# An order of its own for SyncE's loads, another split of the lookups and a separate bias step in a DLRM tower

### What does this kernel compute?

```python
e = jnp.stack([tbl_0[ids[:, 0]], ..., tbl_25[ids[:, 25]]], axis=1)
combined = jnp.concatenate([dense_features[:, None, :], e], axis=1)      # 512 x 27 x 128
interactions = jnp.einsum('bnd,bmd->bnm', combined, combined)
z = jnp.concatenate([dense_features, interactions[:, _TRIU_I, _TRIU_J]], axis=1)
h = jnp.concatenate([z, dense_features], axis=1)
h = jnp.maximum(h @ W_top1 + b_top1, 0.0)      # 607 -> 512
h = jnp.maximum(h @ W_top2 + b_top2, 0.0)      # 512 -> 256
y = h @ W_top3                                 # 256 -> 1
```

### What does the change do?

SyncE gets a list of its own and issues every load (ScalarE issued those of lookup 0 before). The lookups are split 5/3/4 over the stages instead of 4/4/4, so lookup 4 serves all four tiles and one gather falls away (67). The bias product of layer 2 for the last tile is a step of its own, earlier in TensorE's list. The lists of the three engines are new throughout; of these only the beginnings are shown here.

```diff
-LOOKUP_FROM = [0] * 4 + [1] * 4 + [2] * 4
+LOOKUP_FROM = [0] * 5 + [1] * 3 + [2] * 4
...
 PE_ORDER = """
-    lookup 0 0:5; turn 0 0; lookup 0 5:8; turn 0 1; lookup 1 0:3; turn 0 2; lookup 1 3:8; lookup 2 0:6; turn 0
-    3; lookup 2 6:8; lookup 3 0:8; lookup 4 0:2; turn 0 4; lookup 4 2:8; dense1 0 0 4; turn 0 5; turn 1 0;
+    lookup 0 0:2; turn 0 0; lookup 0 2:8; lookup 1 0:5; turn 0 1; lookup 1 5:8; lookup 2 0:3; turn 0 2; lookup 2
+    3:8; lookup 3 0:5; turn 0 3; lookup 3 5:8; lookup 4 0:4; turn 0 4; lookup 4 4:7; turn 0 5; lookup 4 7;
...
+    0; layer2 2 1; gram 3 1 1; dense1 3 0 2; place 3 0 1; bias2 3; place 3 1 2; dense1 3 2 4; layer1 3 0 2;
...
 ACT_ORDER = """
-    distance 0 6; cast 0 0; distance 0 7; cast 0 1; distance 1 6; onehot 0 6; cast 1 0; onehot 0 7; cast 1 1;
-    distance 1 7; onehot 1 6; copy lookup 0; cast 2 0; cast 2 1; copy turn 0 0; onehot 1 7; distance 2 6; copy
-    turn 0 1; onehot 2 6; distance 2 7; onehot 2 7; cast 3 0; copy lookup 1; copy turn 0 2; cast 3 1; distance 3
+    distance 0 6; onehot 0 6; cast 0 0; cast 0 1; distance 0 7; onehot 0 7; cast 1 0; cast 1 1; copy turn 0 0;
+    cast 2 0; distance 1 6; copy lookup 0; distance 1 7; onehot 1 6; distance 2 6:8; onehot 1 7; onehot 2 6;
+    cast 2 1; distance 3 6; copy lookup 1; cast 3 0; onehot 2 7; copy turn 0 1; distance 3 7; cast 3 1; distance
...
+SP_ORDER = """
+    ids; rid; table 0; id; table 1; w1d; dn; table 2; table 3; sm; table 4; table 5; table 6; table 7; mask;
+    w1p; table 8; w2; table 9; table 10; table 11
+"""
...
         @block.sync
         def _(sp):
-            sp.dma_start(ids_sb[:, :, :], ids).then_inc(ids_loaded, 16)
-            sp.dma_start(row_ids_sb[:, :], row_ids).then_inc(row_ids_loaded, 16)
-            sp.dma_start(ident_sb[:, :], ident).then_inc(ident_loaded, 16)
-            sp.dma_start(dense_sb[:, :, :], dense).then_inc(dense_loaded, 16)
-            for u in range(1, TABLE_BUFS):
-                load_lookup(sp, u)
-            sp.dma_start(mask_sb[:, :], mask).then_inc(mask_loaded, 16)
-            sp.dma_start(b2_sb[:, :], b2.to_broadcast([P, H2])).then_inc(small_loaded, 16)
-            sp.dma_start(w3_sb[:, :], w3.to_broadcast([P, H2])).then_inc(small_loaded, 16)
-            for u in range(TABLE_BUFS, EARLY_LOOKUPS + 1):
-                load_lookup(sp, u)
-            sp.dma_start(w1d_sb[:, :, :], w1_dense).then_inc(w1d_loaded, 16)
-            sp.dma_start(w1p_sb[:, :, :], w1_pairs).then_inc(w1p_loaded, 16)
-            sp.dma_start(w2_sb[:, :, :], w2).then_inc(w2_loaded, 16)
-            for u in range(EARLY_LOOKUPS + 1, LOOKUPS):
-                load_lookup(sp, u)
...
+            run("sp", {"ids": load_ids, "rid": load_row_ids, "id": load_ident, "dn": load_dense, "mask": load_mask,
+                       "sm": load_small, "w1d": load_w1_dense, "w1p": load_w1_pairs, "w2": load_w2,
+                       "table": load_lookup})
...
+            def bias2(tile):
+
+                pe.wait_ge(small_loaded, 32)
+                pe.wait_ge(y_done, tile)
+                nc.tensor.matmul(h2_ps[:, :], ones_sb[:, :], b2_sb[0:1, :], start=True, stop=False)
+
             def layer2(tile, part):
                 if part == 0:
                     if tile == 0:
                         pe.wait_ge(w2_loaded, 16)
-                        pe.wait_ge(small_loaded, 32)
-                    else:
+                    elif tile < TILES - 1:
 
                         pe.wait_ge(y_done, tile)
-                    if tile == TILES - 1:
-                        nc.tensor.matmul(h2_ps[:, :], ones_sb[:, :], b2_sb[0:1, :], start=True, stop=False)
-
                     pe.wait_ge(h1_copied, tile + 1)
...
-            load_lookup(act, 0)
```

More of the change, by code:

```diff
@@ L200 @@
 PE_ORDER = """
-    lookup 0 0:5; turn 0 0; lookup 0 5:8; turn 0 1; lookup 1 0:3; turn 0 2; lookup 1 3:8; lookup 2 0:6; turn 0
-    3; lookup 2 6:8; lookup 3 0:8; lookup 4 0:2; turn 0 4; lookup 4 2:8; dense1 0 0 4; turn 0 5; turn 1 0;
-    lookup 5 0:8; lookup 6 0:5; gram 0 0 0; lookup 6 5:9; gram 0 0 1; lookup 6 9; turn 1 1; lookup 7 0:3; gram 0
-    1 0; gram 0 1 1; turn 1 2; lookup 7 3:9; turn 1 3; lookup 7 9; place 0 0 2; turn 1 4; lookup 8 0:3; layer1 0
-    0 4; lookup 8 3:9; gram 1 0 0; turn1 0 0 4; gram 1 0 1; lookup 8 9; lookup 9 0:4; turn 2 0; turn 2 1; lookup
@@ L206 @@
[L206 to L210, removed]
@@ L211 @@
-    3 0 2; layer1 3 2 4; turn1 3 0 2; turn1 3 2 4; layer2 3 0; layer2 3 1
+    lookup 0 0:2; turn 0 0; lookup 0 2:8; lookup 1 0:5; turn 0 1; lookup 1 5:8; lookup 2 0:3; turn 0 2; lookup 2
+    3:8; lookup 3 0:5; turn 0 3; lookup 3 5:8; lookup 4 0:4; turn 0 4; lookup 4 4:7; turn 0 5; lookup 4 7;
+    dense1 0 0 4; lookup 5 0; turn 1 0; lookup 5 1:3; gram 0 0 0; lookup 5 3:5; gram 0 0 1; lookup 5 5:8; lookup
+    6 0:3; turn 1 1; lookup 6 3:5; gram 0 1 0; gram 0 1 1; lookup 6 5:10; lookup 7 0:3; place 0 0 2; turn 1 2;
@@ new lines @@
+    lookup 7 3:10; layer1 0 0 4; turn 1 3; lookup 8 0:2; turn 1 4; lookup 8 2:8; turn 2 0; turn1 0 0 4; lookup 8
+    8; gram 1 0 0; lookup 8 9; gram 1 0 1; dense1 1 0 4; gram 1 1 0; lookup 9 0:5; layer2 0 0; lookup 9 5:8;
+    layer2 0 1; turn 2 1; lookup 9 8:10; lookup 10 0; gram 1 1 1; lookup 10 1:5; turn 2 2; lookup 10 5:7; place
+    1 0 2; lookup 10 7:9; layer1 1 0 4; lookup 10 9; lookup 11 0:3; turn 2 3; lookup 11 3:10; turn1 1 0 4; gram
+    2 0 0; layer2 1 0; layer2 1 1; gram 2 0 1; gram 2 1 0; gram 2 1 1; turn 3 0; dense1 2 0 4; place 2 0 2; turn
@@ L212 @@
+    3 1; turn 3 2; layer1 2 0 4; turn 3 3; turn 3 4; turn1 2 0 4; gram 3 0 0; gram 3 0 1; gram 3 1 0; layer2 2
+    0; layer2 2 1; gram 3 1 1; dense1 3 0 2; place 3 0 1; bias2 3; place 3 1 2; dense1 3 2 4; layer1 3 0 2;
+    layer1 3 2 4; turn1 3 0 2; turn1 3 2 4; layer2 3 0; layer2 3 1
 """
 ACT_ORDER = """
-    distance 0 6; cast 0 0; distance 0 7; cast 0 1; distance 1 6; onehot 0 6; cast 1 0; onehot 0 7; cast 1 1;
-    distance 1 7; onehot 1 6; copy lookup 0; cast 2 0; cast 2 1; copy turn 0 0; onehot 1 7; distance 2 6; copy
@@ L227 @@
-    copy turn 3 3; place 2 0 2; turned1 2 0 4; place 3 0 1; place 3 1 2; relu1 3 0 2; turned1 3 0 2
+    distance 0 6; onehot 0 6; cast 0 0; cast 0 1; distance 0 7; onehot 0 7; cast 1 0; cast 1 1; copy turn 0 0;
+    cast 2 0; distance 1 6; copy lookup 0; distance 1 7; onehot 1 6; distance 2 6:8; onehot 1 7; onehot 2 6;
+    cast 2 1; distance 3 6; copy lookup 1; cast 3 0; onehot 2 7; copy turn 0 1; distance 3 7; cast 3 1; distance
+    4 6; onehot 3 6; copy lookup 2; distance 4 7; copy turn 0 2; cast 4 0; onehot 3 7; cast 4 1; cast 5 0;
@@ new lines @@
+    distance 5 6; onehot 4 6; copy lookup 3; onehot 4 7; copy turn 0 3; cast 5 1; copy turn 0 4; copy turn 0 5;
+    cast 6 0; copy lookup 4; twin 0; cast 6 1; onehot 5 6; distance 5 7; onehot 5 7; distance 6 8:10; onehot 6
+    8; copy lookup 5; cast 7 0; distance 7 8; cast 7 1; onehot 6 9; onehot 7 8; copy turn 1 1; distance 7 9;
+    distance 8 8; copy lookup 6; onehot 7 9; cast 8 0; onehot 8 8; distance 8 9; place 0 0 2; cast 8 1; copy
+    lookup 7; onehot 8 9; distance 9 8; onehot 9 8; cast 9 0; copy turn 1 3; twin 1; cast 9 1; turned1 0 0 4;
@@ L228 @@
+    twin 2; cast 10 0; distance 9 9; copy lookup 8; cast 10 1; distance 10 8; onehot 9 9; onehot 10 8; copy turn
+    2 1; cast 11 0; copy lookup 9; distance 10 9; distance 11 8; onehot 10 9; cast 11 1; distance 11 9; place 1
+    0 2; onehot 11 8:10; copy lookup 10; copy turn 2 3; copy lookup 11; turned1 1 0 4; twin 3; place 2 0 2; copy
+    turn 3 1; copy turn 3 3; turned1 2 0 4; place 3 0 1; place 3 1 2; relu1 3 0 2; turned1 3 0 2
 """
 DVE_ORDER = """
-    onehot 0 0:4; low 0 0; low 0 1; onehot 0 4:6; onehot 1 0:5; low 1 0; low 1 1; onehot 1 5; onehot 2 0:3; low
@@ L232 @@
[L232 to L240, removed]
+    onehot 0 0:3; low 0 0; onehot 0 3:6; onehot 1 0; low 0 1; low 1 0; onehot 1 1:6; low 1 1; onehot 2 0; low 2
@@ new lines @@
+    0; onehot 2 1:6; low 2 1; onehot 3 0:6; low 3 0; onehot 4 0; low 3 1; dense; onehot 4 1:3; low 4 0; onehot 4
+    3; low 4 1; onehot 4 4; low 5 0; onehot 4 5; onehot 5 0:6; onehot 6 0:4; low 5 1; onehot 6 4; copy turn 1 0;
+    onehot 6 5:8; low 6 0; low 6 1; onehot 7 0; merge 0 0; low 7 0; onehot 7 1:3; merge 0 1; low 7 1; onehot 7
+    3:8; low 8 0; place 0 0 2; onehot 8 0; low 8 1; onehot 8 1:4; copy turn 1 2; onehot 8 4:8; relu1 0 0 4; copy
+    turn 1 4; copy turn 2 0; onehot 9 0; low 9 0; onehot 9 1:4; low 9 1; onehot 9 4; merge 1 0; onehot 9 5:8;
@@ new lines @@
+    low 10 0; low 10 1; onehot 10 0:7; merge 1 1; onehot 10 7; onehot 11 0; place 1 0 2; onehot 11 1:3; low 11
+    0; low 11 1; onehot 11 3:5; relu1 1 0 4; onehot 11 5:8; copy turn 2 2; layer3 0; merge 2 0; merge 2 1; place
+    2 0 2; copy turn 3 2; copy turn 3 0; relu1 2 0 4; copy turn 3 4; layer3 1; merge 3 0; layer3 2; merge 3 1;
+    place 3 0 1; place 3 1 2; relu1 3 2 4; turned1 3 2 4; layer3 3
+"""
+SP_ORDER = """
```

(40 more changed lines are left out.)

### What did one profiled run look like?

The page is one execution under the profiler, slowest core; times in us unless marked ns, Lnnn a source line. Parts: engine busy times, 40 slices in busy tenths (PEclk is TensorE's granted clock), DMA queues, the critical chain, the costliest instruction groups (busy, mean ns, idle before and its releaser), DMA issues.

```text
span 185.5 us, 3872 instructions
## 1 busy us (share of the span) xinstructions
PE 103.4 (56%) x1580; PEld 77.9 (42%) x1580; DVE 86.8 (47%) x261; ACT 65.3 (35%) x123; POOL 64.9 (35%) x72
## 2 busy tenths in 40 slices
PE   7564193800000000004700878999899999989994
PEld 2243171500000000003500666988598768865773
DVE  2696380000000000006201999999999997464341
ACT  0880343100000000007002899977926754321020
POOL 0677777777777777777400000000000000000000
PEclk9999579675555555555765589999999999999999
DMA  4985239942122112212100067351450000000000
GB/s 71 348 242 176 57 81 350 321 134 57 44 57 57 49 50 57 55 44 58 46 0 0 9 176 199 116 167 32 146 170 4 0 4 0 4 7 4 4 0 0
DMA packets 10334, 15.73 MB, mean 85 GB/s; under 512 B 2514, under 2 KB 6414, under 8 KB 10318
## 3 DMA queue, kind: packets, MB, share of 16 engines
q1 hardware_dynamic: 7593, 10.39, 18.3%
q0 software_dynamic: 2176, 4.46, 8.7%
q10 hardware_dynamic: 549, 0.64, 1.2%
HBM read 15.49 MB, written 0.00 MB: 84 GB/s over the span
## 4 chain that ended last, share of the span: by engine, by line
another core or an unknown queue 42%; PE 34%; ACT 11%; DVE 5%; issue 3%; DMA 3%; ACTq 0%; DVEq 0%
PE turn_ps L508 7%; PE turn_ps L509 6%; PE h_ps L573 5%; PE gram_ps L528 5%; PE h_ps L603 4%; ACT high_sb L668 3%; DMA lookup_ids_sb<-in_lookup_ids 3%; ACT feats L639 2%; ACT onehot_sb L683 2%; PE turn_ps L493 2%; DVE onehot_sb L740 2%; ACT onehot_sb L690 2%; PE h_ps L560 2%; PE place_ps L545 1%
## 5 line engine op out<-in xcount | busy, mean ns | idle before, releaser
L462 POOL DMA_INDIRECT rows_sb<-in_tbl,ids_sb x68 | 64.7, 951 | 25.2 <-issue 20.4
L508 PE MATMUL turn_ps<-onehot_sb,high_sb 128*128 128x256 f32 (+2 forms) x108 | 41.6, 398 | 21.4 <-DVE onehot_sb L740 11.0
L740 DVE TENSOR_SCALAR_CACHE_REDUCE onehot_sb<-lookup_ids_sb,row_ids_sb 128x256 fp32r<-128x256 int16 (+2 forms) x84 | 45.7, 591 | 8.8 <-remote 4.9
L749 DVE TENSOR_TENSOR low_sb<-table_sb,high_sb 128x512 fp32r<-128x512 f32 (+2 forms) x24 | 16.3, 684 | 70.5 <-issue 58.2
L493 PE MATMUL turn_ps<-ident_sb,rows_sb 128*128 128x128 f32 x68 | 11.8, 291 | 54.9 <-ACT feats L635 50.2
L668 ACT CAST high_sb<-table_sb 128x512 fp32r<-128x512 f32 (+2 forms) x24 | 14.6, 618 | 69.2 <-remote 63.9
L509 PE MATMUL turn_ps<-onehot_sb,low_sb 128*128 128x256 f32 (+2 forms) x108 | 38.6, 370 | 0.0
L508 PEld LDWEIGHTS turn_ps<-onehot_sb,high_sb 128*128 128x128 f32 x108 | 22.5, 209 | 26.1 <-DVE onehot_sb L740 11.9
L493 PEld LDWEIGHTS turn_ps<-ident_sb,rows_sb 128*128 128x128 f32 x68 | 8.3, 148 | 58.9 <-ACT feats L635 51.6
L509 PEld LDWEIGHTS turn_ps<-onehot_sb,low_sb 128*128 128x128 f32 x108 | 23.0, 213 | 2.0 <-issue 0.2
L639 ACT COPY feats<-turn_ps 128x512 f32<-128x512 f32 (+2 forms) x12 | 12.2, 1013 | 12.2 <-PE turn_ps L493 7.0
(11 more groups left out here) (50 smaller groups left out, 68.5 us busy)
## 6 DMA issues: line engine op xcount, KB each, us to landing
table_sb<-in_tbl SPq DMA_DIRECT2D x11, 256.0 KB, 4.1
table_sb<-in_tbl SPq DMA_DIRECT2D x6, 320.0 KB
lookup_ids_sb<-in_lookup_ids SPq DMA_DIRECT2D x11, 128.0 KB, 3.8
rows_sb<-in_tbl,ids_sb POOLq DMA_INDIRECT x68
table_sb<-in_tbl SPq DMA_DIRECT2D x5, 192.0 KB
w1p_sb<-in_w_pairs SPq DMA_DIRECT2D x1, 768.0 KB
w1d_sb<-in_w_dense SPq DMA_DIRECT2D x1, 512.0 KB
w_sb<-in_w SPq DMA_DIRECT2D x1, 512.0 KB
```

Of the source, the lines that this page charges most:

```text
L462: pool.indirect_dma_start(out=rows_sb[:, GATHERS.index((tile, slot)), :], out_offset=None, in_=tables[f], in_offset=bass.IndirectOffsetOnAxis(
L508: nc.tensor.matmul(bank, high_sb[0:rows, u % 2, c, :], picked, start=c == 0, stop=False)
L740: nc.vector.tensor_scalar(onehots(u, [c])[:, 0, :], lookup_ids_sb[:, u % TABLE_BUFS, LOOKUP_FROM[u] * P:B], row_ids_sb[:, row:row + 1], No ...
L749: last = nc.vector.tensor_tensor(low_sb[:, u % 2, first:end, :], table_sb[:, at, first:end, :], high_sb[:, u % 2, first:end, :].bitcast(FP ...
```

### What were the times without the change?

| | before |
|---|---|
| median of 3 runs | 185.7 us |
| the profiled execution: time, span | 187.31 us, 185.5 us |
| mean granted TensorE clock | 0.798 |
| busy: PE, DVE, ACT, POOL | 103.4, 86.8, 65.3, 64.9 us |
| VectorE busy in 34 to 84 us | 0.00 us |
| share of the chain that ended last put down to "another core or an unknown queue" | 42% |
| queue of the loads (q1), queue of the gathers (q0) | 10.39 MB, 4.46 MB |

### What was expected?

Two stages were to set the time: ScalarE's long waits, then a full VectorE (102 to 150 us). 185.7 - 1.25 + 0.8 - 0.3 gave about 185 us; a modest weight on the weights' traffic made it 183, range 158 to 193.

### What happened to the run time?

Change in run time: +1.9%.

| | before | after |
|---|---|---|
| median of 10 runs | 186.26 us (185.52 to 187.21) | 190.25 us (188.59 to 191.6) |
| after over before | | 1.0192, 95% interval 1.0149 to 1.0234 |
| profiled execution: span | 185.5 us | 188.2 us |
| first gather starts, last one ends | 5.23, 90.32 us | 2.74, 87.18 us |
| ScalarE's last long wait ends | 100.94 us | 96.95 us |

The change makes the kernel slower by 1.9%. (The profiled executions lie 2.7 us apart, the medians 4.0 us.)

What follows compares the result with a forecast made beforehand.

Steps and rivals of the forecast that it cites:

- one gather less: GpSimd issues 68 gathers at 1.25 us each; one fewer gives 1.25 us if the standstill ends with the gathers.
- wider one-hots: Lookup 4 on 512 columns instead of 384: six VectorE one-hots of 0.74 instead of 0.61 us, costing 0.8 us.
- an earlier bias product: Layer 2's bias product issued earlier in the tail: gives 0.3 us at most.
- by the sum little changes: Whole kernel: 185.7 - 1.25 + 0.8 - 0.3, about 185 us.
- the standstill: First stage: ScalarE waits 51.19 us for lookup 3's first half, 12.74 us for lookup 4's; TensorE and VectorE hang on those casts.
- The standstill ends with the gathers: Condition on GpSimd's gathers, issued until 90.3 us: if it holds, one gather fewer gives 1.25 us.
- The weights' traffic delays the casts: At 26 to 34 us (305 GB/s, w1 and w2 included): later weights may return part of 63.9 us; modest weight.
- The split: Lookups 5/3/4: one gather fewer gives 1.25 us, lookup 4's wider one-hots cost VectorE 0.8 us.
- Table 0 later by 1 us, swallowed: At the kernel's start: table 0 is asked for about 1 us later, which the standstill swallows.
- The way to the other side: Last long wait one lookup earlier leaves one more behind it, about 6 us of VectorE: 191 us; slower overall 0.33.

Runs made afterwards that it cites:

- halves apart: Changed kernel with only five of TensorE's pair-product halves moved, in tiles 1 and 3: 189.12 us, 1.0123 of the kernel before.
- old order at the end: Changed kernel with tile 1's pair-product halves moved apart and the three engines' old lists behind lookup 11: 186.2 us, 0.9976 of the kernel before.

### Why was the prediction wrong?

**The main cause: the new order of steps in the lists of TensorE, ScalarE and VectorE, which my sum didn't price.** I forecast 183 us, and about 185 by the sum of one gather less (-1.25), wider one-hots (+0.8) and an earlier bias product (-0.3). The measured median is 190.25 us against 186.26, a ratio of 1.0192 (1.0149 to 1.0234): slower where I had forecast faster, though inside my wide range of 158 to 193. With the old lists put back (and the bias step, which belongs to them) the changed kernel takes 184.56 us, 0.9886 of the kernel before. So the lists cost 3.1%, or 5.7 us. The other parts give 1.1%, where my sum had 0.4%: the load order, which I had put at nothing, gives 0.8% alone. The step that failed is "by the sum little changes": it had three terms, none of them for some hundred and seventy steps of TensorE in a new order, though I had said myself that the engines are full behind the standstill (VectorE 47.34 of 48 us, TensorE 31.28 of 36).

**Where the lists lose.** In the profiled executions the last wait of the standstill ends at 100.94 us before and at 96.95 after; from there to the end 84.6 us become 91.3. The stretch from the last wait to TensorE's last lookup matmul takes 59.9 us in the changed kernel and 55.3 with the old lists, and what follows 31.4 against 29.9: about three quarters of the loss lies in the first stretch. Of TensorE's idle time in this stage, that inside or ahead of the pair products' matmuls with no releaser shown is 1.3 us before, 4.9 us in the changed kernel and 1.0 us with the old lists. (A tile's pair product is four runs of 64 small matmuls, called halves here, since VectorE merges two at a time.) The longest gap, 2.47 us, lies between two matmuls of one half, where the program has no wait; behind it the granted clock fell to half, 1.2 GHz, for 3.4 us, so that the window of 137 to 144 us has a mean of 0.76 against 1.00 with the old lists, by my estimate a loss of 0.24 x 7 = 1.7 us. VectorE, which masks and merges the products, then idles 10.8 us for them instead of 5.1. With tile 1's halves moved apart, and tile 3's in another order, the kernel took 1.0123 of the time before; with tile 1's moved apart and the old order behind the last lookup it took 186.2 us, 0.9976, with 2.1 us idle at the pair products and 4.1 us of VectorE waiting for them. That is 4.0 of the 5.7 us (1.0192 - 0.9976 of 186.3 us). In its profiled execution the part behind TensorE's last lookup matmul is back to 29.8 us, and the part ahead of it still takes 58.0 us instead of 55.3. So what is left, 1.7 us by the medians, lies in the lists ahead of that point; which steps, no run separates. One candidate is that in the new order a chunk of lookup 3 and a group of four transposes are left to TensorE behind the last wait.

**The gaps go with packets of the instruction queue, not with the halves standing together.** Each matmul of these 64 has a weight load of its own, so a half is 128 instructions in 0.7 us. That halves behind one another are not enough for a gap is seen in the kernel before, where two of them ran as one row without any:

```profile
161.28 1.29 PE L528 MATMUL gram_ps<-feats 128*32 128x27 f32 x128
```

And where the halves were moved apart, the gap of 2.47 us shrank to 0.26, but one of 1.19 us came up inside a half that stood alone between two steps of layer 2, and one of 1.31 us in the last two. What all these gaps share is a 16 KB packet of the instruction queue. In all eight traces there are ten gaps over 0.2 us inside a half, and each ends 1.3 to 1.6 us behind the landing of such a packet (us from the span's start, packet records against TensorE's timeline):

```
                        packet landed   matmuls resume   idle before
changed kernel          138.18          139.57           2.47
                        160.83          162.21           0.23
                        172.47          173.76           1.70
halves apart            138.72          140.16           0.26
                        159.68          161.00           0.50
                        171.60          173.20           1.19
                        175.66          176.93           1.31
old order at the end    138.58          139.85           1.21
kernel before           172.06          173.49           0.29
new load order alone    169.54          170.91           0.29
```

It fits a TensorE that has run out of instructions and waits for the next packet. The agreement in time is shown; that the packet is the cause is not, since no run changed the packets alone. Nor does any run show what sets the length of a gap.

**The standstill ends with the gathers: right, and worth more than I said.** I gave one gather less 1.25 us if this held. I missed that the gathers also start 2.49 us earlier (2.74 instead of 5.23 us), since their ids come first and alone. The last gather ended 3.1 us earlier and the wait 4.0 us earlier. With the kernel before and 28 of its 68 gathers left out, the last gather ended 35.5 us earlier (54.8 us) and the time fell from 186.4 to 150.9 us (median of four runs, 147.4 to 153.1): this wait is the largest cost of the kernel, and it belongs to the gathers.

**The weights' traffic delays the casts: wrong.** I gave this a modest weight, and it drew my forecast from 185 down to 183 us and my low bound to 158. With the new load order alone, which moves w1_pairs and w2 behind the standstill, the wait for lookup 3 was 51.22 us against 51.19, though the DMA moved 130 GB/s instead of 305 in 26 to 34 us. The new load order gave 0.8% (1.6 us); its gathers start 2.35 us and end 1.9 us earlier, and the last wait ends 2.0 us earlier.

**The split: right.** Alone it took 0.9963 of the time before (0.9943 to 0.9984), 0.7 us, where 1.25 less 0.8 was forecast: 0.45. Both terms show: the last wait ended 1.6 us earlier, and what follows it took 85.0 us instead of 84.6.

**Table 0 later by 1 us, swallowed: right.** TensorE's first lookup matmul starts at 9.2 us (9.4 before).

**The way to the other side: its time was near (191 us), its mechanism wrong.** I had one lookup more left behind the last wait, at 6 us. But both kernels stood in lookup 3 at that point, with four of its chunks done before and three after. That the number comes near is luck. The run without 28 gathers did leave one lookup more behind its last wait, and there what follows took 88.4 us instead of 84.6: 3.8 us, not 6.

### What carries over to other kernels?

A new order of steps is a term of the sum like any other. Where an engine is full in a stage, look in the trace for idle time inside a step where the program has no wait, and in the new list for producers that moved behind work which doesn't need them. Here three parts of one change gave -0.8, -0.4 and +3.1%, and only the parts taken alone told. And when three engines stand still while a fourth issues gathers, count the gathers first: in this kernel leaving out 28 of them gave 35.5 us, about 1.3 us for each.

### What did the runs show that I had not expected?

**TensorE's semaphore updates arrive late while the gathers run.** In the kernel before TensorE does nothing from 36.4 to 86.1 us, but the trace's records of the semaphore that counts its finished chunks have updates in between, at an even pace, and then a burst (us from the span's start; of the 28 updates due by 101.1 us six records are missing, all ahead of these, which for the kernel before are all from 60 to 101.1 us):

```
before:       62.18 67.78 73.38 78.98 84.58 92.28 96.48 99.28 100.69 100.73 100.77 100.87 100.91 100.96 101.00 101.04 101.08
old lists:    ... 77.42 83.02 90.72 94.23 97.02 97.07 97.11 97.15 97.25 97.30 97.34 97.38 97.42 97.47
few gathers:  ... 42.13 57.52 59.62 61.03 61.07 61.12 61.16 61.20 61.24 61.29 61.33 61.37
```

ScalarE's cast that waits for all chunks of lookup 1 starts at 84.61 us, 0.03 us behind the update at 84.58; TensorE's last matmul of lookup 1 ended at 28.6 us. The cast at 100.94 us waits for the 24 chunks of lookups 0 to 2, and counted back from the 28th update at 101.08, the 24th is the one at 100.91. So the long waits aren't for tables or for work: from 62 to 85 us the updates of finished work come 5.60 us apart, and some 6 to 11 us behind the last gather the rest comes within half a microsecond. The updates of VectorE and ScalarE that were recorded while gathers ran show no such lag: a VectorE one-hot of 0.75 us that starts at 21.61 us has its update recorded at 22.38, a ScalarE step of 0.71 us that starts at 32.04 has it at 32.76.

The Trainium skill, page "TensorE: Matmul & The Clock Gate", section "The cost: per-tile semaphore tail", gives about 26 ns for each increment that TensorE makes, since they are written one after another. The burst (0.04 us from chunk to chunk) is of that order; the 5.60 us beside the gathers are not, and there the measurement decides. Why the updates are held back stays open, and also whether an execution of which nothing is recorded has this wait: all times here are of recorded ones.

**One of the gaps was followed by half a clock.** In the changed kernel 2.47 us of idle time were followed, 0.8 us after they ended, by another 3.4 us at half the clock. The gaps of 1.70, 1.31, 1.21 and 1.19 us in the three kernels with new lists were not: the granted clock stayed at 1.00 behind them. It is one case, in one recorded execution.
